# Spreading the splitting of the expert weights over all 16 attention batches, with ScalarE rounding and GpSimd subtracting

**Profile.** How to read it: one execution, slowest core, us unless ns; L and a number is a source line. 1 busy time by engine, 2 the same in 40 slices (tenths; PEclk the granted TensorE clock), 3 DMA queues, 4 the chain that set the end, 5 groups by cost and what they waited for, 6 DMA issues and landing times. The chain is left out here.

```text
span 1363.3 us, 30054 instructions
## 1 busy us (share of the span) xinstructions
PE 1236.3 (91%) x9183; PEld 886.9 (65%) x9184; DVE 1037.2 (76%) x3237; ACT 756.4 (55%) x1572; POOL 754.1 (55%) x1234
## 2 busy tenths in 40 slices
PE   5999999999878999999999999999973999999996
PEld 4777777777655455555555454645342899889996
DVE  5788888988767788988787879687634567767776
ACT  3676666766544676877777677777630322222221
POOL 4676667666798858584848575752201233323332
PEclk8898889889878999999999999898975999999998
DMA  1011011001102334343443424233418544441110
GB/s 62 19 60 46 6 50 49 19 34 56 50 34 90 118 113 137 125 135 102 127 135 107 147 90 156 85 122 112 136 47 346 210 164 161 165 159 37 34 33 17
DMA packets 65710, 132.63 MB, mean 97 GB/s; under 512 B 5837, under 2 KB 27471, under 8 KB 65584
## 3 DMA queue, kind: packets, MB, share of 16 engines
q1 hardware_dynamic: 61840, 121.73, 25.8%
q0 software_dynamic: 3744, 9.31, 2.2%
HBM read 81.74 MB, written 49.15 MB: 96 GB/s over the span
## 5 line engine op out<-in xcount | busy, mean ns | idle before, releaser
L700 ACT ACTIVATE probs<-att_s 128x512 f32<-128x512 f32 (+2 forms) x768 | 394.1, 556 | 133.6 <-PE att_s L609 93.6
L801 DVE TENSOR_REDUCE row_max<-att_s 128x1 f32<-128x512 f32 x512 | 333.0, 683 | 84.5 <-PE att_s L585 82.4
L585 PE MATMUL att_s<-kp,qp 64*128 64x512 f32 x512 | 219.6, 480 | 9.6 <-DVE row_max L801 9.1
L609 PE MATMUL att_s<-qp,kp 64*128 64x512 f32 x512 | 207.7, 473 | 11.3 <-DMA qp<-less_rows 6.2
L641 PE MATMUL att_po<-probs,vx 128*17 128x512 f32 (+2 forms) x2048 | 194.8, 484 | 8.3 <-POOL probs L903 8.3
L808 DVE CUSTOM_DVE_ANT_0 att_s<-att_s,band 128x192 f32<-128x192 f32 x512 | 168.9, 382 | 41.4 <-PE att_s L591 41.1
L609 PEld LDWEIGHTS att_s<-qp,kp 64*128 64x128 f32 x512 | 84.3, 191 | 111.4 <-ACT probs L700 59.6
L899 POOL TENSOR_SCALAR_AFFINE_SELECT probs<-probs 128x256 f32<-128x256 f32 x256 | 107.1, 418 | 79.0 <-ACT probs L700 78.7
L916 POOL CAST part_both<-part_raw 128x544 fp32r<-128x544 f32 x64 | 41.1, 643 | 159.2 <-DMA part_raw<-in_experts 126.4
L1423 POOL DMA_INDIRECT moe_xg<-x_dram,moe_now x39 | 41.1, 1055 | 153.3 <-DVE moe_y L1345 150.1
L903 POOL TENSOR_SCALAR_AFFINE_SELECT probs<-probs 128x256 f32<-128x256 f32 x256 | 109.0, 426 | 17.5
(11 more groups left out here) (198 smaller groups left out, 3235.7 us busy)
## 6 DMA issues: line engine op xcount, KB each, us to landing
experts_split<-part_both SPq DMA_DIRECT2D x64, 544.0 KB, 3.4
moe_w<-experts_split SPq DMA_DIRECT2D x16, 1408.0 KB, 11.3
part_raw<-in_experts SPq DMA_DIRECT2D x64, 272.0 KB, 3.7
moe_w<-experts_split SPq DMA_DIRECT2D x8, 1536.0 KB, 14.9
x_dram<-y SPq DMA_DIRECT2D x16, 512.0 KB, 2.9
kv_raw<-in_xT SPq DMA_DIRECT2D x8, 512.0 KB, 4.9
qp<-less_rows SPq DMA_DIRECT2D x256, 4.0 KB
y<-in_x SPq DMA_DIRECT2D x8, 512.0 KB, 4.1
```

Source lines behind the costliest of these rows:

```text
L585: last = pe.matmul(out, qp[mine, pair, j * P:(j + 1) * P], kp[mine, pair, :], start=True, stop=True, tile_position=(mine.start, 0))
L609: last = pe.matmul(out, kp[mine, pair, j * P:(j + 1) * P], qp[mine, pair, :], start=True, stop=True, tile_position=(mine.start, 0))
L700: act.activation(out, in_, ACT.Exp, scale=SCALE).then_inc(probs_ready[kind], 1)
L801: dve.reduce_max(row_max[:, g % 2, c, j:j + 1], s1[:, i % 2, :], axis=AX.X)\
```

**Starting point.**

| what | value |
|---|---|
| median of 3 runs | 1361.28 us (1359.22 to 1362.05) |
| the profiled execution's own time | 1365.06 us |
| its span in the trace | 1363.3 us |
| mean granted TensorE clock | 0.927 |
| busy share: TensorE, VectorE, ScalarE, GpSimd | 91%, 76%, 55%, 55% |

**Task.**

```python
x = _layernorm(x + _L0_attn_ref(x, wq, wk, wv, wo))
x = _layernorm(x + _L0_xattn_ref(x, ctx, mask, mask, W_q, W_kv, W_c))
x = _layernorm(x + _L0_ffn_ref(x, router_w, gate_w, up_w, down_w))

# in _L0_xattn_ref, for q and k (the tables depend on the position only)
x1p = x1 * cos - x2 * sin
x2p = x1 * sin + x2 * cos

# in _L0_ffn_ref
routing_indices = jnp.argmax(router_logits, axis=-1)
for e in range(E):                      # E = 8, I = 704, H = 256
    xe = jnp.where(routing_indices == e, hidden_states, 0.0)
    ye = (silu(xe @ gate_w[e].T) * (xe @ up_w[e].T)) @ down_w[e].T
```

**Patch.** The 64 pieces are spread over all 16 batches, 4 in each. In each piece ScalarE now makes the rounded part, and GpSimd only subtracts it to make the rest; both wait as before for the load and for the store of the piece before. The rotary tables' two steps are put into batches 3 and 5, and their 16 products with the mask become 2 wide ones. In the windowed batches S1 runs 7 slots ahead instead of 5, and nearly all moments of the windowed batches and a few of the cross batches are set anew.

```diff
@@ -46,7 +46,7 @@
 SCALE = float(DH) ** -0.5
 EPS = 1e-5
 EXPERTS = 8
-PARTS = 8
+PARTS, EACH = 8, 4
...
-        PV=(19.4, 20.14, 26.99, 28.95, 33.4, 33.63, 37.21, 41.61,),
-        MN=(2.53, 10.09, 18.21, 26.34,),
-        MT=(5.23, 12.07, 19.86, 28.88,),
...
+        PV=(20.16, 20.8, 28.24, 28.46, 29.62, 33.7, 37.25, 41.01,),
+        MN=(2.48, 9.37, 16.84, 24.18,),
+        MT=(5.16, 12.28, 19.98, 28.23,),
...
+        WL=(1.03, 9.03, 17.03, 24.9,),
+        WS=(4.03, 12.03, 20.03, 28.03,),
+        WD=(7.6, 15.64, 23.47, 31.03,),
...
-        WL=(-2.07, 6.64, 15.26, 24.47, 28.86, 41.98, 50.78, 54.01,),
-        WS=(-0.41, 6.98, 18.01, 27.67, 28.88, 45.06, 51.23, 57.48,),
-        WD=(4.9, 13.26, 27.66, 28.2, 31.81, 48.65, 53.67, 59.75,),
...
+        WL=(2.06, 18.06, 33.98, 50.06,),
+        WS=(8.06, 24.06, 39.56, 54.69,),
+        WD=(14.06, 30.54, 46.06, 62.74,),
...
-LEAD = (5, 9)
+LEAD = (7, 9)
...
@@ -162,7 +165,7 @@
-ONCE = ((moment(1, 2.95), ("NL", 1, 0)), (moment(4, 26.95), ("TB", 4, 0)),
+ONCE = ((moment(1, 2.95), ("NL", 1, 0)), (moment(3, 26.95), ("TB", 3, 0)), (moment(5, 26.95), ("TB", 5, 1)),
         (moment(BATCH - 1, 1.95), ("NW", BATCH - 1, 0)), (moment(BATCH - 1, 2.95), ("NW", BATCH - 1, 1)),
 
@@ -704,6 +707,12 @@
                     gb, gg = divmod(GROUPS * b + g - 1, GROUPS)
                     wait_for(act, chunk_ready, "chunk_ready", "TO", gb, gg)
                     act.activation(sums[:], po[:], ACT.Copy).then_inc(sums_taken[kind], 1)
+                elif kind == "WS":
+                    n = EACH * b + s[2]
+                    act.wait_ge(part_loaded, 16 * (n + 1))
+                    if n > 0:
+                        act.wait_ge(part_stored, 16 * n)
+                    act.activation(part_both[:, 0], part_raw[:], ACT.Copy).then_inc(part_step["WS"], 1)
                 elif kind == "NW":
                     if s[2] == 2:
                         wait_for(act, chunk_ready, "chunk_ready", "OU", BATCH - 1, 1)
@@ -728,7 +737,7 @@
             dve.wait_ge(prep_pool, 2)
             dve.tensor_copy(ident_r[:], ident[:]).then_inc(consts_made, 1)
 
-            def make_tables():
+            def make_bias():
 
                 dve.wait_ge(consts_loaded, 48)
                 dve.tensor_copy(valid[:], mask_u8[:]).then_inc(prep_step, 1)
@@ -736,10 +745,14 @@
                 for part_, bias in enumerate((BIAS_HI, BIAS_LO)):
                     dve.tensor_scalar(key_bias[:, :, part_:part_ + 1], valid[:].unsqueeze(2), bias, -bias,
                                       ALU.mult, ALU.add)
+
+            def make_tables():
+
+                keep = valid[:].unsqueeze(2).to_broadcast([P, BATCH * T, DH]).rearrange("p (b t) d -> p b t d", t=T)
                 for k, table in enumerate((cos_m, sin_m)):
-                    for b in range(BATCH):
-                        keep = valid[:, T * b:T * b + T].unsqueeze(2).to_broadcast([P, T, DH])
-                        last = dve.tensor_tensor(table[:, T * b:T * b + T, :], cos_sin[:, k, :, :], keep, ALU.mult)
+                    last = dve.tensor_tensor(table[:].rearrange("p (b t) d -> p b t d", t=T),
+                                             cos_sin[:, k, :, :].unsqueeze(1).to_broadcast([P, BATCH, T, DH]),
+                                             keep, ALU.mult)
                 last.then_inc(tables_made, 1)
 
             def part(s):
@@ -748,7 +761,10 @@
                 if kind == "NW":
                     weight_low(dve, 3 + s[2])
                 elif kind == "TB":
-                    make_tables()
+                    if s[2] == 0:
+                        make_bias()
+                    else:
+                        make_tables()
                 if kind in FREES:
                     i = s[2]
                     bank = wk[:, banks[s], :]
@@ -909,11 +925,6 @@
                 elif s[0] == "S2" and not is_cross(s[1]):
                     mask(s)
                 elif s[0] == "WS":
-                    n = PARTS * (s[1] - BATCH) + s[2]
-                    pool.wait_ge(part_loaded, 16 * (n + 1))
-                    if n > 0:
-                        pool.wait_ge(part_stored, 16 * n)
-                    pool.tensor_copy(part_both[:, 0], part_raw[:]).then_inc(part_step["WS"], 1)
                     wait_for(pool, part_step, "part_step", *s)
                     pool.tensor_tensor(part_both[:, 1], part_raw[:], part_both[:, 0].bitcast(FP32), ALU.subtract)\
                         .then_inc(part_split["WS"], 1)
@@ -957,13 +968,14 @@
                     rows = rows_out[b - BATCH] if is_cross(b) else rows_mid[b]
                     sp.dma_start(rows, y[:]).then_inc(stored, 16)
                 elif kind == "WL":
-                    pb, k = divmod(PARTS * b + s[2] - 1, PARTS)
-                    wait_for(sp, part_split, "part_split", "WS", pb if pb >= BATCH else -1, k)
-                    sp.dma_start(part_raw[:], experts[b - BATCH, :, s[2] * PART:(s[2] + 1) * PART])\
-                      .then_inc(part_loaded, 16)
+                    pb, k = divmod(EACH * b + s[2] - 1, EACH)
+                    wait_for(sp, part_split, "part_split", "WS", pb, k)
+                    e, n = divmod(EACH * b + s[2], PARTS)
+                    sp.dma_start(part_raw[:], experts[e, :, n * PART:(n + 1) * PART]).then_inc(part_loaded, 16)
                 elif kind == "WD":
                     wait_for(sp, part_split, "part_split", "WS", b, s[2])
-                    sp.dma_start(experts_split[b - BATCH, :, :, s[2] * PART:(s[2] + 1) * PART],
+                    e, n = divmod(EACH * b + s[2], PARTS)
+                    sp.dma_start(experts_split[e, :, :, n * PART:(n + 1) * PART],
                                  part_both[:].bitcast(FP32)).then_inc(part_stored, 16)
                 elif kind == "NL":
                     if s[2] == 0:
```

More of the change, by code:

```diff
@@ L83 @@
     dict(
-        FK=(-9.1, -5.41, -2.52, -2.09, -0.1, 5.94, 7.96, 14.75,),
-        FQ=(-9.31, -7.84, -7.83, -2.21, -0.72, 3.96, 10.8, 10.82,),
-        SP=(-39.48, -34.37,),
-        PV=(19.4, 20.14, 26.99, 28.95, 33.4, 33.63, 37.21, 41.61,),
-        OE=(20.31, 29.01, 33.96, 41.28,),
-        MN=(2.53, 10.09, 18.21, 26.34,),
-        TO=(26.5, 31.15, 35.45, 42.81,),
-        MT=(5.23, 12.07, 19.86, 28.88,),
[L92 to L102, removed]
+        FK=(-7.11, -7.05, -2.28, -0.89, 0.37, 3.23, 7.23, 10.13,),
+        FQ=(-10.95, -9.67, -7.08, -2.11, -0.56, 0.81, 9.72, 11.75,),
+        SP=(-36.35, -32.4,),
+        PV=(20.16, 20.8, 28.24, 28.46, 29.62, 33.7, 37.25, 41.01,),
+        OE=(20.48, 27.79, 33.63, 40.4,),
+        MN=(2.48, 9.37, 16.84, 24.18,),
+        TO=(26.2, 31.77, 35.15, 42.83,),
+        MT=(5.16, 12.28, 19.98, 28.23,),
+        HQ=(-30.11, -24.64, -22.07, -16.73,),
+        PQ=(-28.88, -24.31, -21.4, -16.48,),
+        HK=(-26.39, -24.02, -18.04, -15.46,),
+        PK=(-26.38, -22.49, -17.53, -13.67,),
+        TP=(44.74, 45.07,),
+        HO=(47.54, 50.14,),
+        OU=(48.51, 50.75,),
+        LN=(48.57, 51.32, 55.93, 62.54, 63.15, 63.51, 64.98, 65.79, 67.11, 67.6, 68.95, 68.96, 69.09, 71.48, 72.28,
+            72.77,),
+        LD=(-49.7,),
+        LR=(41.59,),
+        WL=(1.03, 9.03, 17.03, 24.9,),
+        WS=(4.03, 12.03, 20.03, 28.03,),
+        WD=(7.6, 15.64, 23.47, 31.03,),
     ),
     dict(
-        FK=(-12.68, -5.14, -0.85, 8.64, 12.53, 14.87, 22.99, 30.79,),
+        FK=(-12.68, -3.63, -0.85, 8.64, 12.53, 14.87, 22.16, 30.79,),
         FQ=(-10.94, -5.86, -5.02, -3.07, 4.41, 6.99, 20.58, 28.87,),
-        PV=(24.48, 26.15, 31.42, 35.25, 39.98, 43.27, 45.74, 49.16, 56.2, 60.82, 62.13, 65.85, 74.64, 79.58, 81.84,
+        PV=(24.48, 26.15, 31.42, 35.25, 39.98, 43.27, 45.74, 49.16, 56.2, 60.82, 62.32, 65.85, 74.07, 79.58, 81.84,
             82,),
@@ L114 @@
         MT=(10.94, 24.84, 43.66, 56.74,),
-        HQ=(-57.79, -51.48, -43.71, -35.1,),
+        HQ=(-57.79, -51.76, -43.71, -35.1,),
         PQ=(-57.49, -49.54, -43.39, -33.25,),
@@ L121 @@
         OU=(101.97, 105.87,),
-        LN=(103.25, 107.83, 109.88, 113.64, 115.23, 118.06, 122.99, 123.98, 124.45, 125.44, 125.46, 127.17, 129.01,
-            140.62, 141.05, 144.5,),
+        LN=(103.25, 107.83, 111.28, 113.64, 115.23, 119.01, 122.99, 123.98, 124.45, 125.44, 125.46, 127.17, 129.01,
+            137.42, 141.68, 144.5,),
         RX=(146.79, 150.41,),
         LG=(195.45,),
-        WL=(-2.07, 6.64, 15.26, 24.47, 28.86, 41.98, 50.78, 54.01,),
-        WS=(-0.41, 6.98, 18.01, 27.67, 28.88, 45.06, 51.23, 57.48,),
-        WD=(4.9, 13.26, 27.66, 28.2, 31.81, 48.65, 53.67, 59.75,),
-        LD=(-85.39,),
-        LR=(91.38,),
+        LD=(-83.99,),
+        LR=(91.3,),
+        WL=(2.06, 18.06, 33.98, 50.06,),
+        WS=(8.06, 24.06, 39.56, 54.69,),
+        WD=(14.06, 30.54, 46.06, 62.74,),
     ),
 )
-LEAD = (5, 9)
+LEAD = (7, 9)
 BATCHES = 2 * BATCH
```

**Forecast.** The prediction took TensorE to bound both attention stages and GpSimd the stretch between them. Its terms, -3 -3 +3 -1, came to about 4 us off 1361.3: 1357 us, with a range from 1344 to 1373.

**Outcome.** New time over old: 1.0229, so slower.

The changed kernel takes 1392.76 us (median of 4 runs, 1386.31 to 1395.56) against 1360.25 us for the kernel before on the same chip. The ratio is 1.0229, with a 95% interval from 1.0197 to 1.0262. The traced execution took 1386.31 us, the shortest of the four, so the two traces show 21.3 us of the 32.5 us between the medians (1386.31 - 1365.06).

The account below looks back on a forecast made before the run.

Parts of the forecast that it names:

- What bounds the kernel: Both attention stages: TensorE the limit, busy 46.71 of 50 us windowed, 98.58 of 100 us cross; GpSimd from 390 to 410 us.
- 3 us from the cross batches: Cross batches: GpSimd's piece work drops from 15.9 to 5.4 us each, but TensorE hardly waits there; 3 us gained.
- 3 us of the 5.4 as loss: Last windowed batch: masks and first cross stacks already fill GpSimd; 3 us of the pieces' 5.4 us lost.
- 3 us back: From 410 to 430 us, GpSimd busy 18.71 us and TensorE 17.11: fewer, shorter pieces may return 3 us.
- Every windowed batch gains 5.4 us of GpSimd, which fits in the idle time: Windowed batches: 5.4 us more GpSimd and some 2.5 us ScalarE each should fit idle time, except in the last.
- The larger lead and the tables, no more than 1 us: Windowed batches: the tables' wide products and S1's larger lead remove small stalls, no more than 1 us gained.
- The rival, 1373 us: Windowed batches: late loads hold pieces ahead of exponentials and masks; 8 batches at 1.5 us; slower by over 0.2%: chance 0.36.

**Why the prediction was wrong.**

The prediction was 1357 us, in a range from 1344 to 1373, with faster as the likelier side; measured were 1392.76 us against 1360.25, slower by 2.3%.

**The main cause.** The largest loss lies between the two attentions, and it goes with TensorE running longer at the lower of its two clocks. Every batch ends with the store of its rows. From the start of batch 5's store to that of batch 7's the changed kernel takes 159.8 us against 144.0, 15.7 of the 21.3 us between the two traces. TensorE is hardly idle longer there: from batch 5's store to batch 6's 14.0 us against 12.5. It runs slower: the mean clock of that step is 0.64 against 0.82, which is 53 us at 1.2 GHz against 22. As an estimate, 31 us more at half speed are up to 16 us of lost work.

What brings this about is shown in part. GpSimd is full there from about 370 to 430 us in both kernels, where it masks the last windowed batches and builds the first cross stacks. The 144.0 us become 154.1 with the new moments alone and 156.8 with the pieces and the moments of before. In the changed kernel without the pieces in batches 6 and 7 they are 152.0 instead of 159.8. But with those pieces out and the moments of before they are still 152.8, so neither accounts for about 9 us; ScalarE's rounding, the tables in two steps and the moved moments of the cross batches remain, and no run took them apart there.

Two things add to it. Batch 0 ends 9.3 us later, to which both the pieces and the new moments seem to add, as either alone shows 2 to 7 us. And ScalarE's rounding costs 13 us: with the rounding given back to GpSimd the changed kernel took 1379.7 us instead of 1392.8, and from batch 7's store to the last 490.9 us instead of 504.2. Before it was 506.4 us, so without that cost the cross batches would have paid for most of the loss.

In whole kernels, the moments of before gave 1376.4 us and no pieces in batches 6 and 7 gave 1383.7 us, against 1392.8. These savings of 16 and 9 us did not add: both edits at once gave 1376.8 us. The kernel with all three edits, ScalarE's rounding too, was not run.

**What bounds the kernel: right.** TensorE stays busy 46.9 of 50 us in the changed kernel's windowed batches, and GpSimd is full between the two attentions.

**"3 us from the cross batches": right in size, wrong in what makes it up.** With half the pieces there, from batch 7's store to the last it took 504.2 us against 506.4. The step took it that TensorE hardly waits for GpSimd, so that relief of GpSimd is worth little, and that ScalarE's part is free. ScalarE's part cost 13.3 us. Without it the cross batches take 490.9 us, 15.5 less than before; that is the effect of half the pieces, their even spacing and a few moved moments of the cross batches together, and no run took these apart. Against the kernel with the new windowed moments alone, which has all 64 pieces in the cross batches, the gain is 12.4 us (503.3 - 490.9). No wait of TensorE shows where it comes from; part of it is the clock, 0.97 against 0.95, which is some 21 us less at 1.2 GHz and, as an estimate, up to 10 us of work.

**"3 us of the 5.4 as loss" in the last windowed batch, and "3 us back" from 410 to 430 us: this is the step that failed most.** The prediction counted 3 us lost where the pieces' extra 5.4 us of GpSimd meet its masks and first cross stacks, and 3 us won back behind them by fewer and shorter pieces. Together that is zero; measured are 15.7 us of loss from batch 5's store to batch 7's. The sum took GpSimd's extra time alone and left TensorE's speed as it was. The waits for masks grew only from 9.1 to 14.3 us. But from 400 to 460 us TensorE ran at 1.2 GHz for 51 us instead of 14. As an estimate, 37 us more at half speed are up to 18 us of lost work, which is the size of the loss. The estimate is an upper bound and fits other kernels less well: with the moments of before and no pieces in batches 6 and 7, 31 us more at 1.2 GHz between the stores of batches 5 and 7 went with 8.7 us of loss; without these pieces but with the new moments, 7 us more went with 8.0. From 410 to 425 us TensorE still had gaps; from 425 to 460 us the records show it busy nearly throughout, and the clock still stood at 0.50 until about 458 us. Nor did the longest wait set the longest slow stretch. A wait of 7.6 us at 375 us was followed by some 10 us at 1.2 GHz, and one of 4.1 us at 404 us by 51 us; in the kernel before, one of 4.4 us in the same place was followed by 14 us. The Trainium skill, "TensorE: Matmul & The Clock Gate", section "What's actually happening", says that the gate sets the clock by how busy TensorE has been, and that activity releases it. The fall after the stall agrees with it; the long stay at 0.50, with TensorE busy 18.47 of 20 us from 420 to 440 us, does not follow from it in a plain way, and here the measurement decides.

**"Every windowed batch gains 5.4 us of GpSimd, which fits in the idle time": right for batches 1 to 5 as they stood.** They take 239.2 us against 239.7. But the new moments alone make them 232.3 us, and with the pieces added these 7 us are gone again; with the moments of before, the pieces cost these batches nothing (238.0 us).

**"The larger lead and the tables, no more than 1 us" of gain: wrong in sign.** The lead and the new moments alone, without the pieces, give 1370.87 us, a ratio of 1.0071. The tables were changed back in no run by themselves. The moments were read for their effect inside the windowed batches, where they do gain, and not for what they do at both ends of that phase.

**The rival, 1373 us, by pieces that hold up exponentials and masks, so that TensorE idles 1.5 us more in each windowed batch: the right side, by another way.** Batches 1 to 5 lost nothing, and the clock from 130 to 370 us was 0.95 against 0.90. What it said of ScalarE came true elsewhere: with only the rounding moved to ScalarE, at the moments of before, the kernel took 1470.9 us: ScalarE waited 23.1 us for loads and 23.7 us for stores between 500 and 900 us with the exponentials behind it. The Trainium skill, "PSUM — Partial Sum Buffer", section "Engine vs sequencer instructions", calls the queues of ScalarE, VectorE and GpSimd strict FIFO, and these waits agree. In the change a load stands 5 to 6 slots ahead of its rounding in the cross batches and 3 in the windowed ones, with half the pieces in a batch, and ScalarE's waits for pieces are 9.1 us in all.

**What stays open.** Why TensorE's clock stayed low for so long between the attentions: with the pieces out of batches 6 and 7 and the moments of before, TensorE's idle gaps there were as in the kernel before (the longest 4.6 us against 4.4), and the clock was still 0.65 against 0.82. The 9.3 us at the start were located but not traced to one wait. The few moved moments of the cross batches were never undone: with all pieces in the cross batches at their places of before and rounded by ScalarE, the changed kernel took 639.1 us there and the kernel before 602.6, so they may matter. How much of ScalarE's 13.3 us is its copies (32 x 0.66 = 21 us in the cross batches) and how much the order around them isn't shown; the waits of TensorE's weight loads for exponentials differ by only 4.6 us (60.9 against 56.3).

**What to carry to other kernels.**

Put an instruction that waits for a DMA onto an engine where nothing critical stands behind it: the same 64 roundings, which GpSimd did while waiting 159 us unseen, cost 7.9% on ScalarE at the same places. Before spreading background work evenly, find the stretch where its engine is full, and read TensorE's clock there as well as its waits: here it was idle 1.5 us more in the step that grew by 12.8 us. Moments tuned for one phase have to be read at its ends too: here they alone gained 7 us inside the phase and lost more around it.

**What was not expected of the hardware.**

- TensorE's clock stayed at 1.2 GHz for some 51 us (407 to 458 us) after a wait of 4.1 us, though its records show it busy 18.47 of 20 us from 420 to 440 us and 10.00 of 10 us from 440 to 450 us. In the kernel before, a wait of 4.4 us in the same place was followed by some 14 us at 1.2 GHz.
- The cross batches with half the pieces, evenly spaced, and a few moved moments took 490.9 us against 506.4 with GpSimd doing the whole of each piece in both kernels, though no wait of TensorE for GpSimd stands out in them.
